# A scan along the image's width: order of its bank fills, order of ScalarE's work, and dead products from the second step

**Profile.** One profiled execution on the slowest core, in us unless ns is written; L12 is line 12 of the kernel. 1 busy time (PEld: TensorE's weight loads), 2 busy tenths in 40 slices (PEclk: granted clock), 3 DMA queues, 4 the chain that ended last, 5 costly groups with the idle time before them and its releaser, 6 DMA issues.

```text
span 130.0 us, 4785 instructions; the slowest of 8 cores (129.2 to 130.0 us)
## 1 busy us (share of the span) xinstructions
PE 118.8 (91%) x2036; PEld 82.2 (63%) x1868; DVE 96.3 (74%) x407; ACT 89.0 (68%) x169; POOL 44.8 (34%) x81
## 2 busy tenths in 40 slices
PE   2968896999999998997988999999999999999991
PEld 1323352775867756884466887777777777777760
DVE  5878796378998989888775667777676776767662
ACT  4008897799999759993099997888786959542000
POOL 6922967308803215981052022313122131300200
PEclk9999999999999999999998569999999999999997
DMA  3999402211011111100000001010101001010101
GB/s 119 195 329 321 138 26 68 63 35 39 27 56 44 31 55 31 45 0 5 0 0 8 0 0 45 1 47 0 47 0 49 0 3 47 0 47 0 46 1 42
DMA packets 5545, 6.53 MB, mean 50 GB/s; under 512 B 1138, under 2 KB 3892, under 8 KB 5524
## 3 DMA queue, kind: packets, MB, share of 16 engines
q1 hardware_dynamic: 5332, 6.04, 15.5%
q0 software_dynamic: 192, 0.20, 0.5%
HBM read 3.57 MB, written 1.08 MB: 36 GB/s over the span
## 4 chain that ended last, share of the span: by engine, by line
PE 71%; DVE 12%; ACT 6%; issue 3%; POOL 3%; DMA 2%; SPq 0%; DVEq 0%; ACTq 0%; POOLq 0%
PE ps_qk L1032 9%; PE ps_t L1259 6%; PE ps_s L1259 6%; PE ps_v L989 5%; PE ps_o L1259 4%; PE ps_qk L1259 4%; PE ps_x L1259 4%; PE ps_v L1259 4%; PE ps_t L1099 3%; PE ps_o L989 3%; DMA qq<-qkl 2%; DVE bst L782 2%; PE ps_t L1088 2%; POOL pl L424 2%; PE ps_t L1094 2%
## 5 line engine op out<-in xcount | busy, mean ns | idle before, releaser
L387 POOL TENSOR_TENSOR qkl<-qk,qq 128x512 f16<-128x512 f32 x8 | 9.4, 1170 | 18.8 <-ACT qk L526 10.8
L1292 PEld LDWEIGHTS <-wsh 128*128 128x128 f16 x127 | 12.5, 98 | 0.0
L1284 PEld LDWEIGHTS <-wsh 128*128 128x128 f16 x127 | 12.2, 96 | 0.0
L866 DVE TENSOR_REDUCE nmax<-ps_s 128x8 bf16<-128x1024 f32 x8 | 9.7, 1217 | 3.2 <-PE ps_s L1060 3.2
L625 ACT ACTIVATE res<-xo,wtb 64x128 f32<-64x128 f32 x16 | 8.1, 509 | 5.6 <-POOL og L457 5.5
L1002 PE MATMUL ps_s<-blank 128*128 128x512 f16 x28 | 8.1, 445 | 2.3 <-DVE blank L719 2.3
L595 ACT ACTIVATE xlh<-xo,affine 64x128 f16<-64x128 f32 x15 | 9.1, 604 | 1.4 <-DVE affine L714 1.1
L447 POOL TENSOR_TENSOR xrl<-xr,xrh 128x128 f16<-128x128 f32 x7 | 2.9, 421 | 17.9 <-ACT xr L595 17.9
L540 ACT ACTIVATE gst<-gst,eps 128x1 f32<-128x1 f32 x2 | 0.6, 295 | 12.3 <-DVE gst L690 12.3
L457 POOL TENSOR_TENSOR og<-og,res 128x264 f32<-128x264 f32 x7 | 5.2, 739 | 10.4 <-ACT og L636 10.3
L595 ACT ACTIVATE xl<-xo,affine 64x128 f32<-64x128 f32 x14 | 8.4, 602 | 0.2
(11 more groups left out here) (339 smaller groups left out, 520.2 us busy)
## 6 DMA issues: line engine op xcount, KB each, us to landing
raw<-x_taps SPq DMA_DIRECT2D x8, 256.0 KB, 7.0
out<-og SPq DMA_DIRECT2D x8, 132.0 KB, 2.3
xo<-x_rows SPq DMA_DIRECT2D x3, 256.0 KB, 2.9
kk<-kk SPq DMA_DIRECT2D x16, 32.0 KB, 1.9
qq<-qkl SPq DMA_DIRECT2D x16, 32.0 KB, 1.9
kl<-qkl SPq DMA_DIRECT2D x10, 32.0 KB, 1.9
wtb<-w_conv SPq DMA_DIRECT2D x1, 289.0 KB, 5.5
xo<-x_rows SPq DMA_DIRECT2D x2, 128.0 KB, 5.1
```

The source lines that it names most:

```text
L387: nc.gpsimd.tensor_tensor(qkl[s][:], qk[s % 2][:], qq[s][:], ALU.subtract).then_inc(qkl_done, 1)
L866: nc.vector.tensor_reduce(nmax[s][:], ps_s[:], AX_X, ALU.max, negate=True).then_inc(max_done, 1)
L1284: nc.tensor.ldweights(wsh[:, 0, :])
L1292: nc.tensor.ldweights(wsh[:, 0, :])
```

**Old kernel.**

| what | value |
|---|---|
| median of 3 executions | 132.46 us (132.05 to 132.82) |
| profiled execution: its own time, span | 132.06 us, 130.0 us |
| PE, DVE, ACT, POOL busy | 91%, 74%, 68%, 34% of the span |
| chain that ended last, by engine | PE 71%, DVE 12%, ACT 6%, issue 3%, POOL 3% |
| PE granted clock, core 5, 70 to 72 / 72 to 76 / 76 to 78 / 78 to 80 us | 0.58 / 0.50 / 0.71 / 1.00 |
| PE granted clock, core 0, 68 to 69 / 69 to 75 / 75 to 76 us | 0.95 / 0.50 / 0.63 |
| PE busy, core 5, 90 to 120 us | 30.00 of 30 us |

**Reference program.**

```python
x = x + attention_rows(_gn(x))        # dilated 3x3 convs make q, k, v; softmax over the row
x = x + _L1_conv_ref(_gn(x), w, b)    # the scan below

def _L1_conv_ref(inputs, w, b):
    # w: (C, 5, 1, C), a convolution over H with 5 taps
    def step(h, xcol):
        g = jax.nn.relu(conv_col(xcol + h) + b)
        return (g, g)
    xs = jnp.moveaxis(inputs, 2, 0)[::-1]          # columns, from the last of 128 to the first
    _, gs = jax.lax.scan(step, h0, xs)
    return jnp.moveaxis(gs[::-1], 0, 2)
```

**Modification.** In the fill of a chunk's banks the order of q goes from 0, 1, 2, 3 to 0, 2, 1, 3. On ScalarE, `residuals(1)` leaves the place ahead of the loop; in the loop, the eviction of chunk c comes first, then the inputs of chunk c + 2, then the residuals of chunk c + 1 (before: inputs c + 2, eviction c, residuals c + 2). `idle` gives a dead product from step 2 on; before, from step 5 on. Of its callers only `corrections` runs for steps 2 to 4.

```diff
             inputs(1)
             residuals(0)
-            residuals(1)
-            for chunk in range(NCH):
+            for chunk in range(NCH - 1):
+                relu_out(chunk)
                 if chunk + 2 < NCH:
                     inputs(chunk + 2)
-                if chunk < NCH - 1:
-                    relu_out(chunk)
-                if chunk + 2 < NCH:
-                    residuals(chunk + 2)
+                residuals(chunk + 1)
...
             def fill(chunk):
-                for q in range(SETS):
+                for q in (0, 2, 1, 3):
                     yield from fill_high(chunk, q)
                     yield from fill_low(chunk, q)
...
             def idle(n, lhsT, count):
-                if n < 5 or n >= W - SETS:
+                if n < 2 or n >= W - SETS:
                     return
```

**Effect.** Faster: a run takes 0.62% less time than it did.

| | before | after |
|---|---|---|
| median of 6 executions each | 132.60 us (132.05 to 132.91) | 131.51 us (131.16 to 131.77) |
| profiled execution: its own time, span | 132.06 us, 130.0 us | 131.16 us, 129.3 us |
| PE, DVE, ACT, POOL busy | 91%, 74%, 68%, 34% | 92%, 74%, 70%, 35% |
| chain that ended last, by engine | PE 71%, DVE 12%, ACT 6% | PE 76%, DMA 7%, DVE 6%, ACT 2% |
| scan, from the high products of step 1 to those of step 127, eight cores | 59.71 to 60.24 us | 58.77 to 58.85 us |

The ratio of after to before is 0.9938, with a 95% interval of 0.9909 to 0.9968: 0.6% faster. The last row of the table is taken from the timelines of PE (TensorE; DVE is VectorE, ACT is ScalarE, POOL is GpSimd): the start of the second high product of a step (L1295 before, L1292 after), the last one minus the first.

What follows compares the result with a forecast made beforehand. The prediction took TensorE's instruction stream to set the time where the change acts. From 132.46 us it took 0.70 for the first wait and 0.25 for the clock, giving 131.5 us, range 130.8 to 132.3.

Steps and rivals of the forecast that it cites:

- The first wait vanishes, since two right banks are filled first: Second chunk's fill: seven right-hand passes, about 1.1 us, go ahead of the first left one, against TensorE's 0.51 us wait.
- The whole 0.70 us lies on TensorE's path and comes off the end: Early scan: the 1.17 us step interval falls to 0.47 us, and the whole 0.70 us comes off the time.
- ScalarE's new order costs nothing: ScalarE, per chunk: inputs 3.6 us, residuals 1.5 and evictions 1.6, together 6.7, fit in 16 steps, 7.4 us.
- The new fill order asks for the left inputs at the eleventh step, ScalarE has them after eight: Chunk fills: left inputs ready some 8 steps after the last eviction, asked for only at the eleventh.
- the strongest way to a slower kernel: Six fills: late left inputs cost TensorE 0.2 us a chunk, clock falls as before, 133.0 us; slower by over 0.5%: 0.06.
- The clock gives a third or so of what the fall costs, 0.25 us: Scan: dead products at steps 2 to 4 and the lost gap together gain 0.25 us, a third of 0.7 us.

**Why the prediction was right, and which step of it failed.**

The changed kernel took 131.51 us, where 131.5 had been forecast as a sum of 0.70 us for a removed wait and 0.25 us for the clock. The cause of the gain is that TensorE no longer waits for ScalarE in the first 24 steps of the scan, and that takes both new orders, the fill's and ScalarE's. With both in place but without the early dead products the kernel was still faster, 0.9898 (0.9837 to 0.9958) and 0.9945 (0.9918 to 0.9973) of the time before in two measurements; with either order put back alone nothing was left (1.0023 with ScalarE's old order, 1.0086 with the old fill order). The level was met, but one step of the argument was wrong, and that it did no harm to the sum was luck: the 0.70 us would not have come off but for a part of the change that the argument took as worth nothing. (Steps are counted from the scan's first; the third chunk's fill begins at step 22.)

- "The first wait vanishes, since two right banks are filled first": right. One step interval of 1.17 us is 0.47 us, and TensorE passes that place without a wait on all eight cores.
- "The whole 0.70 us lies on TensorE's path and comes off the end": this step failed. The instruction stream of TensorE was taken for the bound, and the list of waits of the slowest core showed just one for ScalarE in the scan. In truth ScalarE was busy without a pause from 65 us to the first evictions at 76.8 to 77.3 us, and TensorE needed the first evicted bank at step 22. On the one core whose clock had never fallen, that second wait could be seen: a step interval of 0.79 us instead of 0.465. On the others it was hidden, because slow steps had made them late. With the new fill order and the early dead products but ScalarE's old order, the first wait was gone, that interval grew to 1.44 to 1.54 us on all cores, and the time was 132.43 us against 132.14 before.
- "ScalarE's new order costs nothing": true, and far too little. It was weighed as a possible cost only. It is what turns the removed wait into time: taking one residual, 1.55 us, from in front of the first evictions is enough; with the inputs still ahead of the evictions the kernel took 131.25 us, against 132.48 before, and its step 22 had no wait.
- "The new fill order asks for the left inputs at the eleventh step, ScalarE has them after eight": right, and needed. With the old fill order and ScalarE's new one each of the six later fills waited, step intervals of 0.75 us, and the kernel took 133.22 us against 132.14. That is the wait which the prediction had named as the strongest way to a slower kernel, each about 0.2 us, as it had put it, and each made its step 0.29 us longer; the new fill order is what avoids it.
- "The clock gives a third or so of what the fall costs, 0.25 us": right in size (0.26 us in the mean of the cores' scans), for reasons that were not foreseen. In the profiled execution before, seven cores fell to 1.2 GHz between 68 and 71 us, for 3.4 or 6.8 us; after, none fell in the scan before 120 us. But on a core that fell for 6.8 us, step 24 came only 0.25 to 0.46 us later than on the core that did not fall (12.11 to 12.32 us after step 1, against 11.86), as the second wait for ScalarE was spent in slow steps instead. With the three dead products alone, in the kernel before, every core stayed at 2.4 GHz there, even across the 0.5 us wait, and the time was 131.87 against 132.14 us, which is no certain difference.

How the parts add up: on the core that kept its clock the scan from step 1 to step 127 went from 59.71 to 58.79 us. The two waits (0.67 and 0.33 us of step intervals) give 0.99 us of that by step 24, and the rest of the scan was 0.07 us longer, so 0.92 us is left. The seven others went from 59.88 to 60.24 down to 58.8 us; the 0.17 to 0.53 us that they had over 59.71 was the clock. The mean gain is 1.17 us, and the slowest core's time fell by 1.09 us, where 0.95 had been forecast from the first wait and the clock.

The timelines also show the clock's price: a step took 0.535 us at 1.2 GHz and 0.465 at 2.4, so 3.4 us at the low clock cost a core 0.4 to 0.5 us, measured as scans of 59.21 to 59.29 against 58.8 us in the kernel without the early dead products. The Trainium skill, "TensorE: Matmul & The Clock Gate", section "Terms", puts the penalty at the time below full clock times (1 - K/N), K/N being the granted share of the clock, by which it would be an estimated 1.7 us for 3.4 us at half clock; the trace does not agree here: in a scan of dependent steps each became 15% longer, not twice as long.

Left open: what the early dead products are worth with both orders in place. Without them more cores had a lower clock (33 of 96 readings of a core's mean clock under 0.983; with them 5 of 48, and 2 of 48 where the inputs stood ahead of the evictions). Against that last kernel the mean core span was 0.18 us longer, but the time of the slowest core, 131.58 against 131.25 us, is not apart by its intervals.

**What to carry to other kernels.**

When an engine runs without a pause up to the place where another waits for it, taking away that wait may only bring the next one forward: follow the late engine to the next buffer that it has to free, and count the work that stands in front of it. Look for that in the core that ran at full clock, for a slow core can hide it. Two orders that gain nothing alone may gain together, so a change of several parts is judged by putting back one part at a time.

**What the runs showed of the hardware.**

- The clock of the same program fell on seven of eight cores in one execution, at different places: on three (0, 1, 7) at 68.4 to 69 us, ahead of the 0.5 us wait, on four at 70 to 71 us, after it began, and each stayed low for 3.4 or 6.8 us. TensorE had been busy 1.66 of 2 us from 64 to 66 us both on core 0, which fell, and on core 6, which did not. The Trainium skill, "TensorE: Matmul & The Clock Gate", section "What's actually happening", says that one kernel's count of slow matmuls differs from run to run; the spread over cores here agrees.
- With the three dead products at steps 2 to 4 (68.18, 68.67 and 69.01 us on core 0 of the changed kernel) none of the eight cores fell in the scan before 120 us in four profiled executions: of the changed kernel, of the kernel before with them alone, of the changed one with the inputs first, and of the changed one with the old fill order. Two of these kernels have the wait of 0.5 us. Without them, three and none of the eight cores fell in two profiled executions of the changed kernel, and seven in the one of the kernel before. With ScalarE's old order and the new fill order, whose wait at 77 us is 0.8 to 0.9 us long, six cores fell after it although the dead products were there.
